# A layer of attention and routed experts on one core: products of three float32r passes become one fp32 matmul each

## The chip, the cores and the metric

The kernel runs on one core of one Trainium2 chip. The metric is the device time of the whole program in microseconds; less is better. It is given as the median of three runs.

## The reference

For 8 sequences of 512 rows of 128 numbers (4096 rows in all), everything in fp32:

```python
xn = layernorm(x)
s = attn(xn)                # RMS norm, q, k, v; 16 heads of 64; windows of 128 keys, causal,
                            # and 32 rows per sequence chosen by a scorer as keys for all; w_out; + xn
g = silu(ffn(xn))           # shared: (silu(xn @ sg) * (xn @ su)) @ sd, 1024 wide
                            # routed: 8 experts, top 2, capacity 640 rows, 512 wide:
                            #   (silu(rows @ rg[e]) * (rows @ ru[e])) @ rd[e], weighted, added
out = x + s * g
```

## The kernel before

It is one program with three stages, one behind the other, each a block of hand-written instruction streams for the five engines. The order on each engine is the order in the code; engines wait for each other by semaphores only. There is no planner: where an instruction stands in its stream was decided by hand.

Many products are done on *split* operands. An fp32 operand is copied to float32r (the high part, slot 0 of a pair), and the rounding error is written as a second float32r tile (the low part, slot 1, by a subtraction). The helper `product` (line 146) then issues three matmuls into one accumulator: high by high, high by low, low by high (lines 148 to 150). All other matmuls (down projections, scores, attention times v, output, transposes) take fp32 operands as they are.

**Stage 1** (lines 162 to 611), a loop over the 8 sequences (*batches*). VectorE does the layer norm in four parts (ln_a to ln_d), with GpSimd's power in between (norm_help); TensorE turns the rows (turn_rows, line 565), ScalarE copies them to xnT (line 512) and again to the high part of xnT2 (513), and VectorE makes the low part (468) at the head of its body, before route_d of the batch before. TensorE then does the router's nine-column matmuls (583) and, in 8 steps j of 128 hidden columns, gate and up (up_gate, 546 and 548: two products of 512 columns), with the down part of the step before (557) behind them. ScalarE takes silu of the gate (520), VectorE multiplies (455); a bank is used again two steps later. Between the steps VectorE's plan (lines 469 to 483) places the routing of this batch and the layer norm of the next: ln_a behind step 2, ln_b behind 3, ln_c behind 4, ln_d behind 5. GpSimd scatters each batch's rows to the experts' rows in DRAM by 8 indirect DMAs (309), as soon as route_d has given the places. The weights of the shared part are split by ScalarE (530) and VectorE (462, 463; half of it behind step 0 of batch 0), those of the first two experts at the end of the stage (536 to 537, 498 to 499).

**Stage 2** (614 to 969), a loop over 8 experts e, buffers i = e mod 2. SP loads rows and weights two experts ahead. TensorE turns the rows of the next expert (922); ScalarE copies them to the high part of xgT2 (717, 718), VectorE makes the low part (756) behind steps 2 and 3. Eight steps of two products of 320 columns (930, 932), down of the expert before (941: 20 fp32 matmuls). GpSimd splits the attention's weights (split_attention) and each expert's gate and up weights (split_expert, which waits for the load and for TensorE's last use); SP's next load into the unsplit buffer waits for that split (we_low, 663). Beside the steps of experts 6 and 7 the 32 chosen rows of each sequence are found: a scan on VectorE (794), picks and transposes on TensorE (880, 889, 897), and their keys by fp32 matmuls of 256 columns with the unsplit wk (908).

**Stage 3** (972 to 1525), a loop over 8 sequences b and 4 groups g of four heads, 32 *steps*. In a step TensorE does the scores of four tiles of 128 rows (1074), between them the values of the step before (values_local 1092, values_global 1102), then the projections of the next step (project: m 0 to 3 are q and k with 512 columns, 4 and 5 are v with 256) mixed with the turns of the probabilities (1122), and in step g = 0 the output of the sequence before (1131). VectorE masks the scores and takes the greatest (mask_scores 1234; the scores of tile w + 1 go into the same banks when it has read those of tile w), makes the low part of the chosen keys' turned probabilities (global_low, 1264) between the masks of tiles 0 and 1, the low part of the next sequence's hTs (low_part, 1224) behind the mask of tile 1 in g = 3, and empties the projections' banks. ScalarE does the exponentials (1391) and copies the turned probabilities (1409); GpSimd multiplies them with the reciprocals (1478), spreads the chosen values over a block-diagonal tile (1463) and splits it (1468, 1470), and gathers the experts' outputs (1487).

## Time and profile before

| | us |
|---|---|
| median of 3 runs | 846.79 |
| lowest and highest run | 846.5, 848.58 |
| span of the profiled execution | 846.3 |
| TensorE busy in it | 798.3 (94%) |
| TensorE, chain of waits: share by line, products (lines 148, 149, 150) | 7%, 6%, 6% |
| instructions in it | 22006 |

Times are microseconds from the start of the span. PE is TensorE's matmul, PEld its weight load, DVE VectorE, ACT ScalarE, POOL GpSimd, SP the sync engine. A matmul's record runs from its start to the last result, so records of a stream overlap: the distance between starts is what one costs. Both float32r and fp32 operands are shown as f32 in a matmul's row. Lines 148 to 150 are the helper's, so its rows are told apart by the tiles.

### The profile page before, as it was taken

To read this page: it belongs to the slowest core of one execution; us is meant where nothing else is said; L and a number is where in the kernel's file an instruction comes from. 1 tells how busy PE (TensorE), PEld (TensorE's weight loads), DVE (VectorE), ACT (ScalarE), POOL (GpSimd) and SP (SyncE) were. 2 spreads that over 40 slices of the span, in tenths; PEclk is the share of its full clock that TensorE was granted. 3 is DMA by queue.
4 is the path that set the end of the run, shared out by engine and by line. 5 is a ranking of instruction groups with operands and counts; after the bars stand their busy time and mean duration, and the time that the engine had idled before them with its cause. 6 is when DMAs were issued, how large, how long until landed. Compare 5 with 4: busy or idle time off the path is not lost.

```text
span 846.3 us, 22006 instructions
## 1 busy us (share of the span) xinstructions
PE 798.3 (94%) x7150; PEld 673.2 (80%) x7150; DVE 532.4 (63%) x2141; ACT 448.5 (53%) x1465; POOL 471.2 (56%) x632
## 2 busy tenths in 40 slices
PE   4998999995999999999999999999999999999996
PEld 3877777784999886778878878878878878877875
DVE  4766666662434644676686686686686686686574
ACT  3322222322433334786676676676676677677573
POOL 4356556556232502777576576576577577577572
PEclk9999999997999999999999999999999999999999
DMA  8011001603133301000010010000010000000000
GB/s 248 17 35 38 32 30 37 211 26 96 39 112 124 98 17 29 11 18 2 10 30 12 9 28 12 9 28 12 9 28 12 9 28 12 9 24 18 10 30 26
DMA packets 43532, 33.61 MB, mean 40 GB/s; under 512 B 3936, under 2 KB 38752, under 8 KB 43488
## 3 DMA queue, kind: packets, MB, share of 16 engines
q1 hardware_dynamic: 38336, 24.13, 9.3%
q0 software_dynamic: 4096, 8.40, 3.3%
q8 instruction: 25, 0.41, 0.2%
q10 hardware_dynamic: 1056, 0.52, 0.2%
q14 instruction: 19, 0.16, 0.1%
HBM read 20.98 MB, written 12.06 MB: 39 GB/s over the span
## 4 chain that ended last, share of the span: by engine, by line
PE 48%; DVE 4%; ACT 4%; issue 3%; POOL 1%; DVEq 0%; ACTq 0%; POOLq 0%
PE bank L1074 10%; PE bank L1122 7%; PE bank L148 7%; PE bank L1131 6%; PE bank L150 6%; PE bank L149 6%; PE bank L1092 4%; ACT ex L1391 3%; DVE sm L1234 2%; ACT oT L1402 1%; DVE pTg L1264 1%; PE bank L1145 1%; DVE nmx L1234 0%; DVE late L1273 0%; PE bank L1200 0%
## 5 line engine op out<-in xcount | busy, mean ns | idle before, releaser
L1391 ACT ACTIVATE ex<-sm,nmx 128x160 f32<-128x160 f32 x512 | 212.8, 417 | 71.5 <-DVE nmx L1234 45.8
L1478 POOL TENSOR_TENSOR prob<-ex,rec 128x512 f32<-128x512 f32 x128 | 133.0, 1039 | 143.5 <-DVE rec L1243 143.5
L1234 DVE CUSTOM_DVE_ANT_0 sm<-bank,maskb 128x160 f32<-128x160 f32 x512 | 134.6, 319 | 72.8 <-PE bank L1074 65.1
L1074 PE MATMUL bank<-kT,qT 64*128 64x160 f32 x1024 | 125.6, 326 | 0.5
L1409 ACT ACTIVATE pT<-bank 128x512 f32<-128x512 f32 x128 | 73.3, 591 | 87.8 <-PE bank L1122 87.6
L1074 PEld LDWEIGHTS bank<-kT,qT 64*128 64x128 f32 x1024 | 90.2, 185 | 35.8 <-issue 18.0
L520 ACT ACTIVATE sil<-bank 128x512 f32<-128x512 f32 x64 | 38.2, 597 | 123.3 <-PE bank L150 123.3
L1391 ACT ACTIVATION_READ_ACCUMULATOR ex<-sm,nmx 128x1 f32 x512 | 96.1, 188 | 0.0
L557 PEld LDWEIGHTS bank<-wsd,acts 128*128 128x128 f32 x512 | 64.5, 193 | 23.3 <-DVE acts L455 21.4
L557 PE MATMUL bank<-wsd,acts 128*128 128x128 f32 x512 | 71.0, 282 | 12.0 <-DVE acts L455 11.8
L1122 PE MATMUL bank<-ident,prob 128*128 128x128 f32 x512 | 76.9, 273 | 1.0 <-ACT pT L1409 1.0
L1257 DVE COPY vv<-bank 128x512 f32<-128x512 f32 x64 | 43.7, 683 | 49.0 <-PE bank L150 48.9
L1487 POOL DMA_INDIRECT g_st<-eo_dram,gd x64 | 62.6, 978 | 20.9 <-issue 12.5
L1092 PE MATMUL bank<-pT,vv 128*32 128x128 f32 x2048 | 69.0, 276 | 0.3 <-ACT pT L1409 0.3
L1122 PEld LDWEIGHTS bank<-ident,prob 128*128 128x128 f32 x512 | 60.7, 140 | 10.0 <-issue 1.0
L843 DVE TENSOR_TENSOR acte<-sile,bank 128x320 f32<-128x320 f32 x64 | 30.7, 481 | 58.5 <-ACT sile L732 58.3
L309 POOL DMA_INDIRECT xg_dram<-xn_sc,dest_st x56 | 54.7, 976 | 20.0 <-issue 20.0
L455 DVE TENSOR_TENSOR acts<-sil,bank 128x512 f32<-128x512 f32 x64 | 43.9, 686 | 31.5 <-ACT sil L520 28.8
L1092 PEld LDWEIGHTS bank<-pT,vv 128*32 128x32 f32 x2048 | 52.1, 109 | 11.2 <-issue 10.6
L1131 PEld LDWEIGHTS bank<-wo,oT 128*128 128x128 f32 x448 | 51.1, 192 | 3.5 <-ACT oT L1402 3.5
L1131 PE MATMUL bank<-wo,oT 128*128 128x128 f32 x448 | 53.0, 277 | 0.4
L1478 POOL TENSOR_TENSOR probg<-ex,rec 128x128 f32<-128x128 f32 x128 | 51.1, 399 | 0.0
(229 smaller groups left out, 1850.3 us busy)
## 6 DMA issues: line engine op xcount, KB each, us to landing
xg_dram<-zeros SPq DMA_DIRECT2D x1, 2560.0 KB, 15.0
xgr<-xg_dram SPq DMA_DIRECT2D x8, 320.0 KB, 3.5
eo_dram<-late SPq DMA_DIRECT2D x8, 320.0 KB, 2.6
x_st<-in_L_attn_x SPq DMA_DIRECT2D x8, 256.0 KB, 2.8
wge<-in_L_ffn_rg SPq DMA_DIRECT2D x8, 256.0 KB, 3.6
wue<-in_L_ffn_ru SPq DMA_DIRECT2D x8, 256.0 KB, 3.7
wde<-in_L_ffn_rd SPq DMA_DIRECT2D x8, 256.0 KB, 2.9
x_fin<-in_L_attn_x SPq DMA_DIRECT2D x8, 256.0 KB, 2.9
```

What stands on the lines that cost most here:

```text
L148: pe.matmul(o, a[0], b[0], start=not more, stop=False, skip_group_check=more)
L309: pool.indirect_dma_start(out=xg_dram, out_offset=bass.IndirectOffsetOnAxis(ap=to[:, k, w:w + 1], axis=0), in_=rows[:, w, :], in_offset=No ...
L557: i = pe.matmul(down[:, w * D:(w + 1) * D], acts[:, j % 2, w * P:(w + 1) * P], wsd[:, j, :], start=(j == 0 and w == 0), stop=(j == SB - 1) ...
L1074: t = pe.matmul(o[:, blk * KEYS:(blk + 1) * KEYS], qT[par][r0:r0 + 64, blk, w * P:(w + 1) * P], kT[par][r0:r0 + 64, blk, w, :], start=True ...
L1092: pe.matmul(ob[f][32 * c:32 * c + 32, w * P:(w + 1) * P], vv[par][:, w, v0:v0 + 32], pT[:, w, c, :], start=(w == 0), stop=False, skip_grou ...
L1122: t = pe.transpose(o[:, c * P:(c + 1) * P], src, ident[:])
L1131: t = pe.matmul(ob[0][:, w * D:(w + 1) * D], oT[:, g, f, w * P:(w + 1) * P], wo[:, g, f, :], start=(g + f == 0), stop=(g == G - 1 and f == 1))
L1234: t = dve.tensor_tensor_reduce(out=sm[w % 2][:, c0 + c, :], in0=o[:, c * KEYS:(c + 1) * KEYS], in1=maskb[:, w, :], scale=-1.0, scalar=BIG, ...
L1391: t = act.activation(ex[w % 2][:, c, :], sm[w % 2][:, c, :], ACT.Exp, bias=nmx[w % 2][:, c:c + 1], scale=-1.0, accum_out=ssum[w % 2][:, c: ...
L1409: act.activation(dst, o[:], ACT.Copy).then_inc(turn_evac, 1)
L1478: t = pool.tensor_tensor(dst[:, w, :, :], ex[w % 2][:, :, k0:k1], rec[w % 2][:].unsqueeze(2).to_broadcast([P, HG, k1 - k0]), ALU.mult)
L1487: pool.indirect_dma_start(out=g_st[:, k, w, :], out_offset=None, in_=eo_dram, in_offset=bass.IndirectOffsetOnAxis(ap=gd[:, k, w:w + 1], ax ...
```

## The change

Each product becomes one matmul on the unsplit fp32 operands. The split tiles (wsg2, wsu2, xnT2, wge2, wue2, wq2, wk2, wv2, xgT2, the low halves of hTs, pTg and vgbd) go, with every instruction that filled them and the semaphores between. ScalarE still copies xnT, xgT, pTg and hTs once. SP's load of an expert's gate and up weights waits for TensorE's last use of the buffer (egu_done), and TensorE waits for the load (wgu_loaded). wq and wk are kept for the whole program. In the first batch of stage 1 TensorE waits for the shared weights' load instead of their split. The order of the streams is else the same. The diff, without declarations that only follow from this:

```diff
@@ -455,17 +442,7 @@
 
-                def low_parts(f):
-
-                    dve.wait_ge(ws_high, 2)
-                    cols = slice(f * FS // 2, (f + 1) * FS // 2)
-                    dve.tensor_tensor(wsg2[:, 1, cols], wsg[:, cols], wsg2[:, 0, cols], ALU.subtract)
-                    dve.tensor_tensor(wsu2[:, 1, cols], wsu[:, cols], wsu2[:, 0, cols], ALU.subtract).then_inc(ws_low, 1)
-
                 def body(b, first=False, last=False):
-                    dve.wait_ge(xnT_ready, b * 1 + 1)
-                    dve.wait_ge(xnT_high, b * 1 + 1)
-                    dve.tensor_tensor(xnT2[:, 1, :], xnT[:], xnT2[:, 0, :], ALU.subtract).then_inc(xnT_low, 1)
                     if last:
@@ -510,7 +480,6 @@
                     act.activation(xnT[:], tx[0][:], ACT.Copy).then_inc(xnT_ready, 1)
-                    act.activation(xnT2[:, 0, :], tx[0][:], ACT.Copy).then_inc(xnT_high, 1)
                     if not first:
@@ -525,16 +494,9 @@
                                    zeros[:].unsqueeze(1).to_broadcast([P, W, D])).then_inc(eo_stored[k], DMA)
-                act.wait_ge(wffn_loaded, 2 * DMA)
-                for w2, w_sb in ((wsg2, wsg), (wsu2, wsu)):
-                    act.activation(w2[:, 0, :], w_sb[:], ACT.Copy).then_inc(ws_high, 1)
                 body(0, first=True)
...
                     body(b)
-                act.wait_ge(we_loaded, 4 * DMA)
-                for i in range(2):
-                    act.activation(wge2[i][:, 0, :], wge[i][:], ACT.Copy)
-                    act.activation(wue2[i][:, 0, :], wue[i][:], ACT.Copy).then_inc(we_high, 1)
                 save_shared(B - 1)
@@ -542,10 +504,9 @@
                     wait(pe, silu_done, n - 1)
-                    x2 = [xnT2[:, k, :] for k in range(2)]
-                    product(pe, gate[j % 2][:], [wsg2[:, k, j * P:(j + 1) * P] for k in range(2)], x2)
+                    pe.matmul(gate[j % 2][:], wsg[:, j * P:(j + 1) * P], xnT[:], start=True, stop=True)
                     wait(pe, act_ready, n - 1)
-                    product(pe, up[j % 2][:], [wsu2[:, k, j * P:(j + 1) * P] for k in range(2)], x2).then_inc(gu_done, 1)
+                    pe.matmul(up[j % 2][:], wsu[:, j * P:(j + 1) * P], xnT[:], start=True, stop=True).then_inc(gu_done, 1)
 
@@ -582,10 +543,9 @@
                     i.then_inc(lg_done, 1)
-                    pe.wait_ge(xnT_low, b * 1 + 1)
+                    if first:
+                        pe.wait_ge(wffn_loaded, 2 * DMA)
                     for j in range(SB):
-                        if first and j % (SB // 2) == 0:
-                            pe.wait_ge(ws_low, 2 * j // SB + 1)
                         up_gate(b, j)
@@ -660,7 +618,7 @@
                         load_rows(sp, e, i)
-                        sp.wait_ge(we_low, e)
+                        sp.wait_ge(egu_done, (e - 1) * STEPS)
                         sp.dma_start(wge[i][:], rg[bass.ds(e, 1)].rearrange("a d f -> d (a f)")).then_inc(wgu_loaded[i], DMA)
@@ -672,35 +630,7 @@
             def _(pool):
-                def split_attention(k):
-                    w_sb, w2 = ((wq, wq2), (wk, wk2), (wv, wv2))[k]
-                    pool.tensor_copy(w2[:, 0, :], w_sb[:]).then_inc(wsplit, 1)
-                    pool.wait_ge(wsplit, 2 * k + 1)
-                    pool.tensor_tensor(w2[:, 1, :], w_sb[:], w2[:, 0, :], ALU.subtract).then_inc(wsplit, 1)
-
-                def split_expert(r, i):
-
-                    e = r * 2 + i
-                    pool.wait_ge(wgu_loaded[i], r * 2 * DMA)
-                    pool.wait_ge(egu_done, (e - 1) * STEPS)
-                    settle(pool)
-                    pool.tensor_copy(wge2[i][:, 0, :], wge[i][:])
-                    pool.tensor_copy(wue2[i][:, 0, :], wue[i][:]).then_inc(we_high, 1)
-                    pool.wait_ge(we_high, e + 1)
-                    pool.tensor_tensor(wge2[i][:, 1, :], wge[i][:], wge2[i][:, 0, :], ALU.subtract)
-                    pool.tensor_tensor(wue2[i][:, 1, :], wue[i][:], wue2[i][:, 0, :], ALU.subtract).then_inc(we_low, 1)
-
-                pool.wait_ge(wattn_loaded, 3 * DMA)
-                split_attention(0)
-                split_attention(1)
-                with pool.Fori(0, E // 2 - 1) as r:
-                    for i in range(2):
-                        split_expert(r + 1, i)
-                split_attention(2)
-
-                pool.tensor_copy(hTs[:, 0, :], hT_all[:, 0, :]).then_inc(hts_high, 1)
-                pool.wait_ge(hts_high, 1)
-                pool.tensor_tensor(hTs[:, 1, :], hT_all[:, 0, :], hTs[:, 0, :], ALU.subtract).then_inc(hts_low, 1)
+                pool.tensor_copy(hTs[:], hT_all[:, 0, :]).then_inc(hts_ready, 1)
 
@@ -711,11 +641,11 @@
 
-                def turned_high(e, i):
+                def turned(e, i):
 
                     act.wait_ge(xt_done, e + 1)
-                    act.activation(xgT2[i][:, 0, 0:512], tb[0][:], ACT.Copy).then_inc(xgT_high, 1)
-                    act.activation(xgT2[i][:, 0, 512:CAP], tb[1][:, 0:CAP - 512], ACT.Copy).then_inc(xgT_high, 1)
+                    act.activation(xgT[i][:, 0:512], tb[0][:], ACT.Copy).then_inc(xgT_ready, 1)
+                    act.activation(xgT[i][:, 512:CAP], tb[1][:, 0:CAP - 512], ACT.Copy).then_inc(xgT_ready, 1)
 
@@ -749,13 +679,6 @@
             def _(dve):
-                def turned_low(e, i, k):
-
-                    dve.wait_ge(xgT_high, e * 2 + k + 1)
-                    c0, c1 = 512 * k, min(512 * k + 512, CAP)
-                    dve.tensor_tensor(xgT2[i][:, 1, c0:c1], tb[k][:, 0:c1 - c0], xgT2[i][:, 0, c0:c1],
-                                      ALU.subtract).then_inc(xgT_ready, 1)
-
                 BH = B // 2
@@ -926,10 +845,10 @@
                     wait(pe, esilu_done, n - 1)
-                    x2 = [xgT2[i][:, k, h * HALF:(h + 1) * HALF] for k in range(2)]
-                    product(pe, gate[h][:, 0:HALF], [wge2[i][:, k, j * P:(j + 1) * P] for k in range(2)], x2)
+                    rows = xgT[i][:, h * HALF:(h + 1) * HALF]
+                    pe.matmul(gate[h][:, 0:HALF], wge[i][:, j * P:(j + 1) * P], rows, start=True, stop=True)
                     wait(pe, eact_ready, n - 1)
-                    product(pe, up[h][:, 0:HALF], [wue2[i][:, k, j * P:(j + 1) * P] for k in range(2)], x2)\
+                    pe.matmul(up[h][:, 0:HALF], wue[i][:, j * P:(j + 1) * P], rows, start=True, stop=True)\
                         .then_inc(egu_done, 1)
@@ -946,7 +865,7 @@
                         pe.wait_ge(xgT_ready, e * 2 + 1)
-                        pe.wait_ge(we_low, e + 1)
+                        pe.wait_ge(wgu_loaded[i], r * (2 * DMA) + 2 * DMA)
                         for s in range(STEPS):
@@ -1043,20 +961,18 @@
                     if g == 0 and some[0] == 0:
-                        pe.wait_ge(hts_low, b * 1 + 1)
+                        pe.wait_ge(hts_ready, b * 1 + 1)
                     for m in some:
...
                         if m < 4:
-                            w2, blk = (wq2, wk2)[m // 2], 2 * g + m % 2
-                            t = product(pe, o[:], [w2[:, k, blk * P:(blk + 1) * P] for k in range(2)],
-                                        [hTs[:, k, :] for k in range(2)])
+                            w_sb, blk = (wq, wk)[m // 2], 2 * g + m % 2
+                            t = pe.matmul(o[:], w_sb[:, blk * P:(blk + 1) * P], hTs[:], start=True, stop=True)
                         else:
...
                                 u = 2 * (m - 4) + w
-                                t = product(pe, o[:, w * HG * HD:(w + 1) * HG * HD],
-                                            [hTs[:, k, u * P:(u + 1) * P] for k in range(2)],
-                                            [wv2[:, k, g * HG * HD:(g + 1) * HG * HD] for k in range(2)])
+                                t = pe.matmul(o[:, w * HG * HD:(w + 1) * HG * HD], hTs[:, u * P:(u + 1) * P],
+                                              wv[:, g * HG * HD:(g + 1) * HG * HD], start=True, stop=True)
                         t.then_inc(a_done, 1)
@@ -1095,12 +1011,11 @@
                     i, par = b * G + g, g % 2
-                    pe.wait_ge(pTg_low, i + 1)
+                    pe.wait_ge(turn_evac, i * TURNS + TURNS)
                     pe.wait_ge(vgbd_ready, i + 1)
                     for f in range(2):
-                        cols = slice(f * P, (f + 1) * P)
-                        product(pe, ob[f][:], [vgbd[par][:, k, cols] for k in range(2)], [pTg[:, k, :] for k in range(2)],
-                                more=True).then_inc(pv_done, 1)
+                        pe.matmul(ob[f][:], vgbd[par][:, f, :, :].rearrange("p c d -> p (c d)"), pTg[:],
+                                  start=False, stop=True, skip_group_check=True).then_inc(pv_done, 1)
 
@@ -1218,11 +1131,6 @@
             def _(dve):
-                def low_part(b):
-
-                    dve.wait_ge(hts_high, b * 1 + 1)
-                    dve.tensor_tensor(hTs[:, 1, :], hT_all[:, b, :], hTs[:, 0, :], ALU.subtract).then_inc(hts_low, 1)
-
                 def mask_scores(b, g, w):
@@ -1256,12 +1164,6 @@
                         t.then_inc(a_evac, 1)
-
-                def global_low(b, g):
-
-                    i = b * G + g
-                    dve.wait_ge(turn_evac, i * TURNS + TURNS)
-                    dve.tensor_tensor(pTg[:, 1, :], tb[g % 2][:], pTg[:, 0, :], ALU.subtract).then_inc(pTg_low, 1)
 
@@ -1392,10 +1289,10 @@
 
-                def high_part(b):
+                def next_rows(b):
 
                     wait(act, a_done, b * (G * USES))
-                    act.activation(hTs[:, 0, :], hT_all[:, b, :], ACT.Copy).then_inc(hts_high, 1)
+                    act.activation(hTs[:], hT_all[:, b, :], ACT.Copy).then_inc(hts_ready, 1)
 
@@ -1459,15 +1356,8 @@
                     v = vg_all[:, b, g * HD:(g + 1) * HD].rearrange("p (f d) -> p f d", f=2)
-                    wait(pool, vgbd_ready, i)
-                    pool.tensor_tensor(vgd[:], v.unsqueeze(2).to_broadcast([P, 2, HG, 32]),
-                                       own[:].unsqueeze(1).to_broadcast([P, 2, HG, 32]), ALU.mult).then_inc(vg_own, 1)
-                    pool.wait_ge(vg_own, i + 1)
-                    flat = vgd[:].rearrange("p f c d -> p (f c d)")
-                    settle(pool)
-                    pool.tensor_copy(vgbd[par][:, 0, :], flat).then_inc(vg_high, 1)
-                    pool.wait_ge(vg_high, i + 1)
-                    pool.tensor_tensor(vgbd[par][:, 1, :], flat, vgbd[par][:, 0, :], ALU.subtract).then_inc(vgbd_ready, 1)
+                    pool.tensor_tensor(vgbd[par][:], v.unsqueeze(2).to_broadcast([P, 2, HG, 32]),
+                                       own[:].unsqueeze(1).to_broadcast([P, 2, HG, 32]), ALU.mult).then_inc(vgbd_ready, 1)
 
```

## Rows read from the trace of the kernel before

**Rows 1.** The page, busy time of each engine (us, share of the span, instructions).
```profile
PE 798.3 (94%) x7150; PEld 673.2 (80%) x7150; DVE 532.4 (63%) x2141; ACT 448.5 (53%) x1465; POOL 471.2 (56%) x632
```

**Rows 2.** Stretches: length, busy us of each engine (instructions), PEclk, DMA share, GB/s.
```profile
53.02:56.53 3.51, 3.51 (x12) 3.19 (x13) 2.38 (x9) 0.00 (x0) 0.97 (x1) 0.51 0.00 0
...
177.16:205.56 28.40, 19.48 (x123) 16.83 (x123) 12.34 (x45) 7.42 (x14) 15.65 (x18) 0.90 0.20 61
...
331.70:846.00 514.30, 506.25 (x5164) 414.51 (x5160) 350.38 (x1475) 346.73 (x1264) 328.22 (x463) 1.00 0.06 17
```

**Rows 3.** Matmuls by line and shape: xcount | busy, mean ns | idle before.
```profile
L148 PE MATMUL bank<-wv,hTs 128*128 128x256 f32 x128 | 41.5, 324 | 0.1
...
L148 PE MATMUL bank<-xnT,wsg 128*128 128x512 f32 x64 | 31.3, 489 | 0.0
...
L148 PE MATMUL bank<-xgT,wge 128*128 128x320 f32 x64 | 22.1, 346 | 1.4 <-DVE xgT L756 1.4
```

**Rows 4.** Timeline of TensorE, stage 1: start us, length us, engine line operation.
```profile
131.84 0.40 PE L149 MATMUL bank<-xnT,wsg 128*128 128x512 f32 x1
...
133.00 0.60 PE L572 MATMUL bank<-ident,h_st 128*128 128x128 f32 x4
```

**Rows 5.** Timeline of TensorE, stage 2, products of 320 columns.
```profile
213.93 0.31 PE L148 MATMUL bank<-xgT,wge 128*128 128x320 f32 x1
...
214.81 0.31 PE L148 MATMUL bank<-xgT,wge 128*128 128x320 f32 x1
```

**Rows 6.** Timeline of TensorE, stage 3, products of 256 columns.
```profile
611.01 0.28 PE L149 MATMUL bank<-wv,hTs 128*128 128x256 f32 x1
...
611.59 0.60 PE L1122 MATMUL bank<-ident,prob 128*128 128x128 f32 x4
```

**Rows 7.** Line 908, fp32 matmuls of 256 columns: durations ns min/median/max.
```profile
L908 PE MATMUL bank<-hgT,wk x16: 378/379/483, 311.9 to 316.5; 128*128 128x256 f32 x16
```

**Rows 8.** Timeline of TensorE, stage 2, fp32 matmuls in a run.
```profile
314.88 1.99 PE L908 MATMUL bank<-hgT,wk 128*128 128x256 f32 x8 [0.15 <-ACT kg_all L722]
316.71 4.63 PE L941 MATMUL bank<-wde,acte 128*128 128x128 f32 x40
```

**Rows 9.** Timeline, start of stage 1.
```profile
9.53 1.09 PE L565 MATMUL bank<-ident,xn_st 128*128 128x128 f32 x4 [9.53 <-DVE xn_st L386]
...
12.12 1.04 ACT L530 ACTIVATE wsu<-wsu 128x1024 fp32r<-128x1024 f32 x1
...
14.71 0.68 DVE L468 TENSOR_TENSOR xnT<-xnT 128x512 fp32r<-128x512 f32 x1
...
15.44 0.80 PE L148 MATMUL bank<-xnT,wsg 128*128 128x512 f32 x1
```

**Rows 10.** Timeline of TensorE, a wait in the middle of a batch of stage 1.
```profile
98.36 0.39 PE L150 MATMUL bank<-xnT,wsu 128*128 128x512 f32 x1
100.33 1.16 PE L557 MATMUL bank<-wsd,acts 128*128 128x128 f32 x8 [1.58 <-DVE acts L455]
```

**Rows 11.** Timeline of VectorE in the same stretch.
```profile
98.00 0.16 DVE L345 TENSOR_TENSOR t<-yv 128x4 f32<-128x4 f32 x1 [2.28 <-POOL yv L280]
```

**Rows 12.** Timeline, from stage 1 to stage 2.
```profile
205.56 1.30 PE L922 MATMUL bank<-ident,xgr 128*128 128x128 f32 x5 [7.52 <-PEq L1528]
...
208.28 0.64 PE L148 MATMUL bank<-xgT,wge 128*128 128x320 f32 x1 [1.41 <-DVE xgT L756]
```

**Rows 13.** Timeline of TensorE, stage 2, expert 6.
```profile
293.54 0.63 PE L880 MATMUL bank<-ident,sel 8*128 8x8 f32 x8 [1.67 <-DVE sel L794]
```

**Rows 14.** The page, DMA issues: count, KB each, us from issue to landing.
```profile
wge<-in_L_ffn_rg SPq DMA_DIRECT2D x8, 256.0 KB, 3.6
```

**Rows 15.** Timeline of TensorE, stage 3, the scores of tiles 0 and 2.
```profile
435.35 0.81 PE L1074 MATMUL bank<-kT,qT 64*128 64x160 f32 x8
...
439.18 1.24 PE L1074 MATMUL bank<-kT,qT 64*128 64x160 f32 x8
```

**Rows 16.** Timeline of VectorE, stage 3, between the scores of tiles 0 and 1.
```profile
437.29 0.69 DVE L1264 TENSOR_TENSOR pTg<-bank,pTg 128x512 fp32r<-128x512 f32 x1
```

More of the change, by code:

```diff
@@ L104, in recurrent_layer @@
         wv = sb("wv", [D, H * HD])
-        wq2, wk2, wv2 = (sb(f"w{c}2", [D, 2, H * HD], F32R) for c in "qkv")
+        wq = sb("wq", [D, H * HD])
+        wk = sb("wk", [D, H * HD])
         wo = sb("wo", [P, G, 2, D])
@@ L142, in recurrent_layer @@
         scattered = sem("scattered")
-        hts_high, hts_low = sem("hts_high"), sem("hts_low")
+        hts_ready = sem("hts_ready")
         consts = sem("consts")
-        def product(pe, o, a, b, more=False):
-            pe.matmul(o, a[0], b[0], start=not more, stop=False, skip_group_check=more)
-            pe.matmul(o, a[0], b[1], start=False, stop=False, skip_group_check=more)
-            return pe.matmul(o, a[1], b[0], start=False, stop=True, skip_group_check=more)
         def load_rows(sp, e, i):
@@ L479, in body @@
                             silu_up(b, j)
-                        if first and j == 0:
-                            low_parts(1)
                         for part in plan.get(j, []):
@@ L562, in turn_rows @@
                     pe.wait_ge(xn_ready, b * 1 + 1)
-                    wait(pe, xnT_high, b * 1)
+                    wait(pe, xnT_ready, b * 1)
                     for w in range(W):
@@ L619, in sem @@
                 return s2.enter_context(nc.semaphore(name))
-            xgT2 = [sb(f"xgT2{i}", [D, 2, CAP], F32R) for i in range(2)]
+            xgT = [sb(f"xgT{i}", [D, CAP]) for i in range(2)]
             acte = [sb(f"acte{i}", [P, RB, CAP]) for i in range(2)]
@@ L637, in stage2 @@
             assert E - 4 == NG // 8
-            wgu_loaded = [sem(f"wgu_loaded{i}") for i in range(2)]
-            xgT_high = sem("xgT_high")
             xt_done, xgT_ready, egu_done, esilu_done = sem("xt_done"), sem("xgT_ready"), sem("egu_done"), sem("esilu_done")
@@ L739, in body @@
                                 save_keys(1)
-                turned_high(0, 0)
+                turned(0, 0)
                 body(0, first=True)
@@ L844, in body @@
                                               ALU.mult).then_inc(eact_ready, 1)
-                            if s in (2, 3) and not (last and i == 1):
-                                turned_low(e + 1, 1 - i, s - 2)
                             if isinstance(r, int):
@@ L853, in body @@
                                 strike(r, i)
-                for k in range(2):
-                    turned_low(0, 0, k)
                 body(0)
@@ L985, in stage3 @@
             vv = [sb(f"vv{i}", [P, W, HG * HD]) for i in range(2)]
-            vgd = sb("vgd", [P, 2, HG, 32])
-            vgbd = [sb(f"vgbd{i}", [P, 2, 2 * HG * 32], F32R) for i in range(2)]
+            vgbd = [sb(f"vgbd{i}", [P, 2, HG, 32]) for i in range(2)]
             sm = [sb(f"sm{i}", [P, HG, KEYS]) for i in range(2)]
@@ L995, in stage3 @@
             pT = sb("pT", [P, W, HG, P])
-            pTg = sb("pTg", [P, 2, S], F32R)
+            pTg = sb("pTg", [P, S])
             oT = sb("oT", [P, G, 2, S])
@@ L1318, in step @@
                     mask_scores(b, g, 0)
-                    if not fresh:
-                        global_low(b if g else b - 1, (g - 1) % G)
                     for part in parts[0]:
@@ L1323, in step @@
                     mask_scores(b, g, 1)
-                    if g == G - 1 and not last:
-                        low_part(b + 1)
                     for part in parts[1]:
@@ L1407, in save_turned @@
                         o = tb[(g + u) % 2]
-                        dst = pT[:, u, :, :].rearrange("p c q -> p (c q)") if u < W else pTg[:, 0, :]
+                        dst = pT[:, u, :, :].rearrange("p c q -> p (c q)") if u < W else pTg[:]
                         act.activation(dst, o[:], ACT.Copy).then_inc(turn_evac, 1)
```

34 lines of the change are left out of this document (9 added, 25 removed).

## The prediction

> **What bounds the kernel.** I read the busy shares first: TensorE is busy 94% of the span, VectorE 63%, GpSimd 56%, ScalarE 53% [rows 1]. The three stretches say where that holds. Stage 3 is 514.30 us of 846.3 with TensorE busy 506.25, and the last batch of stage 1 with the gap behind it is 28.40 us with only 19.48 busy [rows 2]. So in stage 3 what TensorE does is the time, but for short waits, and at the end of stage 1 something else is. A busy share says nothing of how fast an engine works, since records overlap; so I price matmuls by the distance from one start to the next, not by their mean length.
>
> **The price of a product.** Before, a product is three float32r records. Six starts of 512-column records span 131.84 to 133.00, five distances, so 0.232 us each [rows 4] and 0.696 a product. With 320 columns it is 213.93 to 214.81 over six records, 0.147 each [rows 5], 0.440 a product. With 256 columns it is 611.01 to 611.59 over five, 0.116 each [rows 6], 0.348 a product. That is about one column per cycle of 2.4 GHz and some 0.01 to 0.02 on top.
>
> After, a product is one fp32 matmul. What does that cost? Line 908 is such a matmul already, unsplit, 256 columns. It issues 8 matmuls (four m, two k), and the trace has 16 records [rows 7]: an fp32 matmul is two records. The last eight take 1.99 us in all; less the first one's 0.483, the seven others take 0.215 each [rows 7, 8]. So one record runs 256 columns in 0.215 to 0.216, which is two cycles per column (0.2133) and 0.003 on top. The fp32 matmul takes four cycles per column where the three passes take three. For 128 columns the forty records of line 941 give (4.63 - 0.27)/39 = 0.11 each, in line with it [rows 8].
>
> Carried to the widths of the change, by two cycles per column and 0.003: 512 columns 2 x 0.4297 = 0.859; 320 columns 2 x 0.2697 = 0.539; 256 columns 2 x 0.216 = 0.432. No fp32 record of 512 columns is in the trace. Its bounds are 0.232 (the float32r record of that width) and 0.464 (twice that); I take 0.430, by the 256-column row, which is the nearest in kind, and the 160-column records of the scores are fp32 too.
>
> Counts [rows 3]: 64 first passes of each shape stand for 64 products. 512 columns: gate and up of the shared part (128), q and k (128), the chosen values (64), in all 320. 320 columns: gate and up of the experts, 128. 256 columns: v, 128. **Added on TensorE:** 320 x 0.163 = 52.2, 128 x 0.099 = 12.7, 128 x 0.084 = 10.8, sum 75.7 us. By stage: 20.9 in stage 1, 12.7 in stage 2, 31.3 + 10.8 = 42.1 in stage 3.
>
> A page says more than this row. The Trainium skill's "FP8 and Floating Point Precision", TensorE Precision Notes, has true fp32 as four passes, high and low of each operand with each other. If each of the four cost what a float32r record costs here, the products would be 0.928, 0.588 and 0.464 and the sum 108 us instead of 76. Line 908's records at 0.216 speak for a pair that shares its overhead, so the 76 stays.
>
> **What the change takes away.** The splits run on ScalarE, VectorE and GpSimd. They are worth only what TensorE waits for them.
>
> *Start.* The transposes end at 9.53 + 1.09 = 10.62, but ScalarE still splits the shared weights until 12.12 + 1.04 = 13.16 before it copies their result; then VectorE's low part ends at 14.71 + 0.68 = 15.39 and the first product starts at 15.44 [rows 9]. Without splits the copy goes 2.5 earlier at most, and the nine-column matmuls of line 583 stand before the first product as they do now. I take 2.1 back, between 1.5 and 2.5.
>
> *Stage 1, batches 1 to 6.* TensorE stops once per batch (one stands here for six): the last pass of step 5 starts at 98.36, the next matmul at 100.33, so 1.97 against a distance of 0.232, a wait of 1.74 [rows 10]. It is for the acts of step 4, which in VectorE's queue stand behind the layer norm of the next batch, and that waits for GpSimd's power, 2.28 us [rows 11], queued behind eight scatters. That chain starts from route_d at the head of the batch. Up to there TensorE gets 11 products x 0.163 = 1.8 us more to do, and route_d no longer stands behind the low part of xnT. So the wait is covered: 6 x 1.74 = 10.4 back. If only half were covered it would be 5. In batch 1 the granted clock fell to 0.51 (1.2 of 2.4 GHz) for 3.51 us behind this wait [rows 2], half of that lost, 1.75; without the wait I expect it not to fall.
>
> *Last batch of stage 1.* TensorE idles 7.52 us before the first transpose of stage 2 [rows 12]; that waits for the scatters of batches 6 and 7, one after the other on GpSimd, which start with route_d of batch 6 at the head of the last batch, and for the loads behind them. The 16 products' 2.6 us more lie inside that idle time, and the chain starts some 0.7 us earlier, by the low part (0.68 [rows 9]) that stood before route_d: 3.3 back. Stage 1 in sum: 20.9 - 2.1 - 10.4 - 1.75 - 3.3 = **+3.3**.
>
> *Stage 2.* The first product waits 1.41 for VectorE's low part [rows 12]; ScalarE's copy remains, so 0.7 back. The 1.67 us wait for the scan in expert 6 [rows 13] shrinks by the low part ahead of the scan and by two steps' longer products, 0.6. The small waits for one step's answer get 0.1 to 0.2 us of cover each, I take an estimate of 1.4 for all eight experts (0.5 to 3). SP's weight loads now wait for TensorE's last use of the buffer instead of GpSimd's split, and TensorE waits for the load itself. Nothing: between the two lies one whole expert, 16 products x 0.539 and the 4.63 of the down part [rows 8], some 13 us, against 3.6 for a load [rows 14]. Without that cover it would be 3.6 for each of six experts. Behind that wait in SP's queue stand the load of the down weights and the store of two experts before, both of which wait for later work of TensorE anyway. Sum 12.7 - 2.7 = **+10.0**.
>
> *Stage 3.* The eight records of scores take 0.81 us where nothing waits and 1.24 for tile 2: 0.43 lost [rows 15]. VectorE has the low part of pTg (0.69) between the masks of tiles 0 and 1 [rows 16]; without it the mask of tile 1 starts when its scores are there. In one step of four something else (a reciprocal) stays in that place, and in one the loss is small; I take 0.33 on average, 31 steps: 10.2. The first projections and the first step, where TensorE waits for VectorE to empty a bank (0.69 for 512 columns [rows 16], and its round trip, against a product of 0.696 and then 0.859), give an estimate of 1.2: eight such places by 0.15. Small waits of that kind in the batches: 0.3 each, 2.2. The wait in the scores of tile 1 is a round trip and stays. GpSimd's two splits of the values are off the path. At the very end one longer pair adds 0.3, which is in the sum. 42.1 - 13.6 = **+28.5**.
>
> Sum: 3.3 + 10.0 + 28.5 = 41.8. The profiled execution has a span of 846.3, 0.5 under the median of 846.79 that I predict against: 846.3 + 41.8 = **888 us**. About 0.3% (2.5 us) is what a measurement of this kernel can tell from no change.
>
> **Rivals.**
> A: *The waits stay.* They are latencies and move along with TensorE; only the start and the idle end of stage 1 give back (5.4), and the rest of 75.7 is paid: 846.3 + 70.3 = 917. For it: the waits are round trips in part. Against it: one of the waits begins behind GpSimd, another behind a VectorE instruction that goes.
> B: *More comes back.* If TensorE's slack in stage 3 (514.3 - 506.3 = 8.0 [rows 2], and as much again that lies inside groups, like the 0.43 of [rows 15]) were used up too, stage 3 gives 24 instead of 13.6 and stage 2 another 2: 876.
> C: *Faster.* The place is the fp32 record of 512 or 320 columns. If it took one cycle per column as float32r does, a product would be 2 x 0.232 or 2 x 0.147, the 256-column one as measured: -74.2 - 18.7 + 10.8 = -82, and 764; if the whole matmul were a single record of 0.232, 0.147 and 0.116, -216 and 630. It decides from a record of 0.364 us down: there 320 x (0.728 - 0.696) + 23.5 equals the 34 that come back. Against it is line 908, with two cycles at 256 columns; nothing in the trace shows why 512 should be cheaper.
> D: *No change*, because another engine sets the pace: 846. Against it is 506 of 514 us busy.
>
> The Trainium skill's "TensorE: Matmul & The Clock Gate", Back-to-back issue gap, gives a matmul a gap of N/2.4 + 2.5 ns by its columns alone. That speaks for the far end of C: one gap of 0.216 for a product of 512 columns, and about 623 us. The trace does not agree for fp32: a matmul of 256 columns on line 908, by that rule 0.109, takes two gaps of 0.216.
>
> **Numbers.** The forecast gets 0.81, A 0.08, B 0.06, C 0.03, D 0.02. The range goes from B to short of A, with stage 1's half cover and the bounds of the small waits: 875 to 907. Faster 0.03, same 0.02, slower 0.95.
>
> **What would show it.** The gate, up, q, k and v matmuls: two records each, starts 0.43 apart at 512 columns, 0.27 at 320, 0.216 at 256. No stop of 1.7 us behind step 5 in stage 1, no fall of the clock near 53 us, the first product near 13.3. TensorE's idle time before stage 2 some 3 us shorter, stage 2 starting about 3 us later. Scores of tile 2 near 0.85. A batch of stage 3 about 3.6 us longer (4 x (6 x 0.163 + 4 x 0.084) = 5.3 less 1.6). A record spacing other than 0.43 would make the prediction wrong, and so would a new wait of TensorE on weights or rows in stage 2.

## The result, and the profile after

The kernel after took **876.91 us** (874.69 to 880.06, four runs) against 847.68 for the kernel before: ratio 1.035, interval 1.032 to 1.038. The forecast was 888 with a range of 875 to 907. The direction and the range held, and so did the main of the mechanism (a price paid on TensorE, part of it returned by waits that go); the size was 11 us too high. The profiled executions have spans of 873.3 and 846.3, so +27.0 where the sum said +41.8. All figures by stage come from these two. The profiled one of the kernel after is among its two quicker runs (875.15; the medians differ by 29.2).

The page of the kernel after, busy time and the granted clock in 40 slices, and its longest waits of TensorE (waiting line, releaser: us in all, times, longest):

```profile
PE 847.0 (97%) x6574; PEld 599.2 (69%) x6574; DVE 498.0 (57%) x2070; ACT 444.5 (51%) x1451; POOL 399.9 (46%) x537
...
PEclk9999999998999999999999999999999999999999
```
```profile
PE bank L526 <- DVE xn_st L373: 9.3, 1, 9.3
PE bank L841 <- PEq L1418: 4.1, 1, 4.1
PE bank L1058 <- ACT oT L1299: 2.2, 2, 1.8
PE bank L970 <- PEq L1418: 1.7, 1, 1.7
...
PE bank L544 <- ACT xnT L482: 0.7, 1, 0.7
PE bank L849 <- ACT xgT L647: 0.7, 1, 0.7
...
PE bank L518 <- DVE acts L442: 0.5, 1, 0.5
```

The same view of the kernel before:

```profile
PE bank L557 <- DVE acts L455: 11.8, 13, 2.0
...
PE bank L922 <- PEq L1528: 7.5, 1, 7.5
PE bank L583 <- ACT xnT L512: 3.1, 1, 3.1
...
PE bank L880 <- DVE sel L794: 1.7, 1, 1.7
...
PE bank L148 <- DVE xgT L756: 1.4, 1, 1.4
```

TensorE is busy 97% against 94% [rows 1], and the other engines have less to do. The wait for the acts of stage 1 went from 11.8 us in 13 places to 0.5 in one, the one ahead of stage 2 from 7.5 to 4.1, and the one for the scan (`sel`) is no longer in the list. No new wait of TensorE on weights or rows appeared.

**The fp32 product.** Timeline of TensorE in the kernel after, stage 1:

```profile
131.31 1.02 PE L509 MATMUL bank<-xnT,wsu 128*128 128x512 f32 x2
132.17 0.60 PE L533 MATMUL bank<-ident,h_st 128*128 128x128 f32 x4
132.60 1.02 PE L507 MATMUL bank<-xnT,wsg 128*128 128x512 f32 x2
133.46 1.02 PE L509 MATMUL bank<-xnT,wsu 128*128 128x512 f32 x2
134.32 0.94 PE L518 MATMUL bank<-wsd,acts 128*128 128x128 f32 x7
```

Each product is two records, and 132.60, 133.46 and 134.32 are 0.86 apart (0.859 forecast). For 320 columns, the same view in stage 2:

```profile
294.82 0.70 PE L851 MATMUL bank<-xgT,wue 128*128 128x320 f32 x2
295.36 0.70 PE L849 MATMUL bank<-xgT,wge 128*128 128x320 f32 x2
...
296.43 0.70 PE L849 MATMUL bank<-xgT,wge 128*128 128x320 f32 x2
```

294.82 to 296.43 is three products, 0.537 each (0.539 forecast), and 256 columns gave 0.433 (0.432). So the added 75.7 us stand, and 75.7 - 27.0 = **48.7 us came back** instead of 34 (46.5 by the medians).

**Where it came back.** Stretches of the kernel after, cut at the first product (it starts at 12.85, the cut is 0.05 behind it), the first transposition of stage 2 and the first projection of stage 3 (length, busy us of each engine, granted clock, DMA share, GB/s), and under them those of before:

```profile
12.90:204.17 191.27, 185.48 (x925) 120.72 (x926) 111.36 (x503) 46.63 (x79) 100.83 (x120) 1.00 0.20 64
204.17:327.29 123.12, 119.84 (x710) 95.65 (x711) 44.31 (x93) 41.59 (x101) 0.61 (x2) 0.98 0.25 74
327.29:873.30 546.01, 538.84 (x4928) 380.36 (x4928) 337.80 (x1447) 353.15 (x1269) 292.28 (x400) 1.00 0.06 17
```
```profile
15.44:205.56 190.12, 169.69 (x1053) 144.32 (x1054) 119.31 (x516) 52.02 (x90) 99.32 (x116) 0.98 0.19 61
205.56:323.00 117.44, 110.97 (x839) 106.40 (x839) 50.94 (x109) 41.00 (x101) 34.93 (x33) 0.95 0.25 77
323.00:846.30 523.30, 514.77 (x5248) 419.98 (x5248) 355.46 (x1486) 349.98 (x1269) 328.59 (x464) 1.00 0.06 17
```

| part | added | length, after less before | came back | forecast |
|---|---|---|---|---|
| start | 0 | -2.5 | 2.5 | 2.1 |
| stage 1 | 20.9 | +1.2 | 19.7 | 15.5 |
| stage 2 | 12.7 | +5.7 | 7.0 | 2.7 |
| stage 3 | 42.1 | +22.7 | 19.4 | 13.6 |

Of the signs that the prediction named, two came out otherwise: stage 2 began 1.4 us earlier (204.2 against 205.6) and not 3 later, and a batch of stage 3 grew by 2.7 (63.83 to 66.51) and not 3.6.

The clock is part of it. Three stretches of before, and one of after, in which the granted clock was 0.5 (1.2 of 2.4 GHz; each row gives length, busy us of the engines as above, clock, DMA share, GB/s):

```profile
53.10:56.50 3.40, 3.40 (x12) 3.11 (x13) 2.37 (x9) 0.00 (x0) 0.89 (x1) 0.51 0.00 0
199.90:213.50 13.60, 6.53 (x26) 6.11 (x27) 1.86 (x4) 2.19 (x6) 6.81 (x5) 0.50 0.37 116
295.40:298.90 3.50, 3.50 (x15) 3.50 (x15) 2.70 (x6) 1.19 (x3) 0.00 (x0) 0.51 0.00 0
```
```profile
203.60:210.40 6.80, 5.54 (x13) 3.68 (x14) 0.49 (x1) 1.20 (x3) 0.61 (x1) 0.51 0.17 49
```

Before, each of the three falls came while or after TensorE had waited (for the acts, for the scatters, for the scan). After, two of the three are gone, and the third is half as long. The forecast had seen the first alone.

### The profile page after: what moved, and what is told of

Read it like the earlier page. It is cut to its first block, busy times and chain, and to the rows that moved or that the text cites. A ratio compares the mean times of both kernels' runs of the same rounds, so it can differ in the third digit from the quotient of the medians.

```text
span 873.3 us, 20535 instructions
## 1 busy us (share of the span) xinstructions
PE 847.0 (97%) x6574; PEld 599.2 (69%) x6574; DVE 498.0 (57%) x2070; ACT 444.5 (51%) x1451; POOL 399.9 (46%) x537
## 4 chain that ended last, share of the span: by engine, by line
PE 61%; ACT 1%; DVE 1%; issue 0%; DVEq 0%
PE bank L970 13%; PE bank L990 12%; PE bank L1035 8%; PE bank L1008 7%; PE bank L1017 7%; PE bank L974 6%; PE bank L1044 6%; PE bank L1058 1%; PE bank L1113 0%; ACT ex L1288 0%; ACT pT L1306 0%; DVE sm L1142 0%; ACT oT L1299 0%; DVE late L1208 0%; DVE late L1204 0%
## 5 line engine op out<-in xcount | busy, mean ns | idle before, releaser
L1306 ACT ACTIVATE pT<-bank 128x512 f32<-128x512 f32 x128 | 75.6, 592 | 115.5 <-PE bank L1035 115.5
L990 PE MATMUL bank<-kT,qT 64*128 64x160 f32 x1024 | 117.3, 324 | 0.0
L990 PEld LDWEIGHTS bank<-kT,qT 64*128 64x128 f32 x1024 | 85.2, 186 | 44.9 <-issue 34.1
L1035 PEld LDWEIGHTS bank<-ident,prob 128*128 128x128 f32 x512 | 63.2, 141 | 35.4 <-issue 29.5
L518 PE MATMUL bank<-wsd,acts 128*128 128x128 f32 x512 | 68.3, 276 | 1.1 <-DVE acts L442 0.5
L1350 POOL COPY kT<-kg_all 128x256 f32 (+1 forms) x32 | 12.8, 401 | 122.7 <-POOLq L1418 122.5
L507 PE MATMUL bank<-xnT,wsg 128*128 128x512 f32 x128 | 67.8, 611 | 0.0
L509 PE MATMUL bank<-xnT,wsu 128*128 128x512 f32 x128 | 65.9, 597 | 0.0
L974 PE MATMUL bank<-wv,hTs 128*128 128x256 f32 x256 | 65.9, 381 | 0.0
L970 PE MATMUL bank<-hTs,wq 128*128 128x512 f32 x128 | 63.7, 619 | 1.7 <-PEq L1418 1.7
```

The lines of the kernel that those rows point to most:

```text
L507: pe.matmul(gate[j % 2][:], wsg[:, j * P:(j + 1) * P], xnT[:], start=True, stop=True)
L509: pe.matmul(up[j % 2][:], wsu[:, j * P:(j + 1) * P], xnT[:], start=True, stop=True).then_inc(gu_done, 1)
L518: i = pe.matmul(down[:, w * D:(w + 1) * D], acts[:, j % 2, w * P:(w + 1) * P], wsd[:, j, :], start=(j == 0 and w == 0), stop=(j == SB - 1) ...
L970: t = pe.matmul(o[:], w_sb[:, blk * P:(blk + 1) * P], hTs[:], start=True, stop=True)
L974: t = pe.matmul(o[:, w * HG * HD:(w + 1) * HG * HD], hTs[:, u * P:(u + 1) * P], wv[:, g * HG * HD:(g + 1) * HG * HD], start=True, stop=True)
L990: t = pe.matmul(o[:, blk * KEYS:(blk + 1) * KEYS], qT[par][r0:r0 + 64, blk, w * P:(w + 1) * P], kT[par][r0:r0 + 64, blk, w, :], start=True ...
```

## The experiments

**1. The price alone.** The kernel before with all splits and all waits for them; only the three passes become one fp32 matmul, of the high parts.

```
 def product(...):
-    pe.matmul(o, a[0], b[0], ...)
-    pe.matmul(o, a[0], b[1], ...)
-    return pe.matmul(o, a[1], b[0], ...)
+    return pe.matmul(o, a[0].bitcast(F32), b[0].bitcast(F32), start=not more, stop=True, ...)
```

> The kernel before with every split and every wait kept; only the three passes of a product become one fp32 matmul, which reads the high parts as fp32 (so the output is that of rounded operands). Theory: the price is 75.7 us, and longer products cover part of what TensorE waited for: in stage 1 six waits of 1.7 and the fall of the clock (12), 2.6 at its end, some 5 in stage 2 and 5 in stage 3; the waits behind VectorE's low parts stay. So 895 to 900. Rival, all of the return comes from the work that is gone: 918 to 922. Rival, all of it comes from cover: as the changed kernel, 877.

Measured 892.05 against 848.14, ratio 1.0525 (1.051 to 1.054), span 890.4, 3 us under the lower end of what was expected, since more is covered. So of 75.7 us only 44.1 arrive with every split still there: **31.6 us are cover**, waits that a longer product hides without any split going. The rest, 890.4 - 873.3 = **17.1 us, is relief**, what the removed splits are worth on top. The same marks in this run (14.92, 208.89, 334.02) give it by part:

| part | cover | relief |
|---|---|---|
| start | 0.5 | 2.1 |
| stage 1 | 17.1 | 2.6 |
| stage 2 | 5.0 | 2.0 |
| stage 3 | 9.0 | 10.4 |

Two rows need care. The 0.5 at the start is no cover, as it lies ahead of every product: in the seven traces of kernels that keep the start of before (this one among them) the first product comes between 14.4 and 15.4, in the four with the new start between 12.5 and 12.9, and the means are 2.05 apart. And this run has a fall of the clock from 872.0 to 875.4, in stage 3, which neither kernel of the comparison has; without its 1.7 us stage 3 would be 10.7 of cover and 8.7 of relief.

Its waits of TensorE say what was covered in stages 1 and 2:

```profile
PE bank L920 <- PEq L1526: 5.2, 1, 5.2
...
PE bank L878 <- DVE sel L792: 0.6, 1, 0.6
...
PE bank L555 <- DVE acts L453: 0.5, 1, 0.5
```

The acts' 11.8 us are at 0.5 already, the scan's 1.7 at 0.6. A batch of stage 1 is 23.26 us here, 23.20 in the kernel after and 22.83 before.

**2. One split put back.** The kernel after, with VectorE's low part of `pTg` again between the masks of tiles 0 and 1, into a buffer that nothing reads, and TensorE's turn waiting for it.

```
+                        if u == 1:
+                            wait(pe, pTg_low, i)
...
+                    dve.tensor_tensor(pTl[:], tb[g % 2][:], pTg[:], ALU.subtract).then_inc(pTg_low, 1)
...
                     mask_scores(b, g, 0)
+                    if not fresh:
+                        global_low(b if g else b - 1, (g - 1) % G)
```

> The changed kernel with the low part of pTg put back on VectorE between the masks of tiles 0 and 1, written to a scratch tile. Theory: the scores of tile 2 wait again, 0.3 to 0.4 us in 31 steps, so 10 to 12 us over the changed kernel: 887. Rival, the waits went because the products are longer: 877, no change to the changed kernel; TensorE's matmuls are all fp32 in both.

Measured 887.32, ratio 1.0468 (1.045 to 1.049). VectorE's timeline and TensorE's in one step of this kernel, both cut:

```profile
464.04 0.32 DVE L1145 CUSTOM_DVE_ANT_0 sm<-bank,maskb 128x160 f32<-128x160 f32 x1
...
464.29 0.69 DVE L1175 TENSOR_TENSOR pTl<-bank,pTg 128x512 f32<-128x512 f32 x1
464.89 0.68 DVE L1181 TENSOR_TENSOR late<-g_st 128x512 f32<-128x512 f32 x1
465.49 0.32 DVE L1145 CUSTOM_DVE_ANT_0 sm<-bank,maskb 128x160 f32<-128x160 f32 x1
```
```profile
464.10 1.13 PE L991 MATMUL bank<-kT,qT 64*128 64x160 f32 x8
465.16 1.08 PE L1009 MATMUL bank<-pT,vv 128*32 128x128 f32 x32
466.17 1.24 PE L991 MATMUL bank<-kT,qT 64*128 64x160 f32 x8
467.34 1.98 PE L1018 MATMUL bank<-pTg,vgbd 128*128 128x512 f32 x4
```

And TensorE in a step of the kernel after:

```profile
462.25 1.13 PE L990 MATMUL bank<-kT,qT 64*128 64x160 f32 x8
463.31 1.08 PE L1008 MATMUL bank<-pT,vv 128*32 128x128 f32 x32
464.32 0.88 PE L990 MATMUL bank<-kT,qT 64*128 64x160 f32 x8
465.13 1.98 PE L1017 MATMUL bank<-pTg,vgbd 128*128 128x512 f32 x4
```

The low part pushes the masks of tile 1 back, and the scores of tile 2, which need a bank that those masks empty, take 1.17 from their start to the next group (466.17 to 467.34) instead of 0.81 (464.32 to 465.13). With this one instruction per step back, the four steps of a batch are 22.34, 14.93, 15.40 and 15.20, in sum 67.87, the same as in experiment 1; in the kernel after they are 21.98 and three times 14.84, 66.50. So in a steady batch the relief of stage 3 is this one instruction, 1.37 a batch, and none of the others. (This run too has a late fall of the clock, 866.9 to 870.3, so its 887.32 holds some 1.7 us that are not the instruction's.)

**3. The change in stage 1 alone** (the other stages as before, so no diff of its own).

> The kernel before with the change made in stage 1 alone (shared part in one fp32 matmul per product, its splits gone); stages 2 and 3 keep three passes. Theory: in stage 1 nearly all of the 20.9 us comes back (start, waits behind step 5, clock, idle end), so stage 2 starts about 1.4 us earlier than before: 844 to 847. Rival, the stages are not independent or the price is paid in full: 855 to 867.

Measured 847.14 (ten runs), ratio 0.9986 (0.998 to 0.9996). Batches of stage 1 took 23.20, and stage 3 began at 320.8 instead of 323.0; of these 2.2 us 0.1 was left in the span. 1.7 of the difference is a fall of the clock from 828.6 to 832.0, in stage 3, which the kernel before has not in its trace. Stage 1 by itself is thus free, no more.

**4. The relief alone.** The kernel before with its three passes, but the low parts of `xnT`, `xgT`, `hTs` and `pTg` are not computed: a product is high by high and twice the low part of the operand that keeps one (the weights, or the chosen values) by high. The first line below repeats the operand that has only a high part, so a[1] or b[1] stands for it.

```
+            a, b = (a, b * 2) if len(b) == 1 else (a * 2, b)
...
-            pe.matmul(o, a[0], b[1], start=False, stop=False, skip_group_check=more)
-            return pe.matmul(o, a[1], b[0], start=False, stop=True, skip_group_check=more)
+            pe.matmul(o, a[1], b[1], start=False, stop=False, skip_group_check=more)
+            return pe.matmul(o, a[1], b[1], start=False, stop=True, skip_group_check=more)
...
-                    dve.tensor_tensor(xnT2[:, 1, :], xnT[:], xnT2[:, 0, :], ALU.subtract).then_inc(xnT_low, 1)
...
```

> The kernel before with three float32r passes per product, but without the low parts of xnT, xgT, hTs and pTg (VectorE's four subtractions in the loops; a product is high by high and then twice the low part of the other operand by high, so the low part of the activations is left out). The splits of weights and of the chosen values stay. Theory: with the subtractions gone stage 3 gets back what it got in the changed kernel, 1.37 us per batch or some 11; stage 1, where the wait hangs on GpSimd's scatters, gets only the 0.7 per batch by which route_d moves, 5; stage 2 some 2. So 828 to 832. Rival, the return of stage 3 needs the longer products too: 840 or more.

Measured 828.86, ratio 0.979 (0.977 to 0.981), span 826.2, 20.1 under the kernel before. A batch of stage 1 is 21.82 (1.0 less), one of stage 3 62.6 (1.2 less). In stage 1 the same waits can be hidden by longer products (2.2) or shortened by earlier work (1.0), and the kernel after is paid for them once: that is why its relief there is small.

**5. The low part moved.** If one VectorE instruction costs 1.37 a batch where it stands, the kernel before could keep it elsewhere, behind the masks of tile 1.

```
                     mask_scores(b, g, 0)
-                    if not fresh:
-                        global_low(b if g else b - 1, (g - 1) % G)
...
                     mask_scores(b, g, 1)
+                    if not fresh:
+                        global_low(b if g else b - 1, (g - 1) % G)
```

> The kernel before, complete, with one call moved: VectorE makes the low part of pTg behind the mask of tile 1 instead of ahead of it. Theory: the scores of tile 2 no longer wait for it, and the values product, which needs it, comes behind the scores of tile 2 and waits at most 0.1 to 0.2 us: 1.0 per batch back, 838 to 841. Rival, the wait only moves from the scores to the values product: 846 to 850.

Missed: 854.6, ratio 1.009 (1.007 to 1.011), and a batch took 64.9, 1.05 *more* than before. In three steps of four the scores of tile 2 did fall to 0.81, but in the same steps those of tile 3 rose from 0.74 to 0.86, 0.86 and 1.23, so that all scores of a batch together gained 0.17. And these waits of TensorE grew (before: L1131 none in the list, L1122 1.0 in 3 places):

```profile
PE bank L1131 <- ACT oT L1402: 4.6, 7, 0.7
PE bank L1122 <- ACT pT L1409: 2.9, 15, 0.6
```

The chosen values' product does not wait for the low part: counted from the first scores of a step, it starts at 4.63 in the second step of a batch, 4.72 before. What comes later is the mask of tile 2, which now stands behind the low part: in that step it starts at 5.26 instead of 4.78, the exponentials of tile 2 on ScalarE at 7.02 instead of 6.51, and ScalarE's copy of the values product (oT), which stands behind them in its stream, at 8.69 instead of 8.18. The output products and the turns wait for copies of that stream. Removing an instruction and moving it are different edits. Two more kernels carried this move. With the layer norm of stage 1 one step later as well:

> As the kernel before with the low part of pTg moved, and in stage 1 the layer norm's parts ln_b, ln_c and ln_d one step later in VectorE's plan. Theory: the acts of step 4 no longer stand behind GpSimd's power, so the wait of 1.7 us in six batches shrinks to 0.5 or less and the clock does not fall near 53 us: 828 to 833. Rival, the acts of the next step wait instead: as with the low part moved alone.

855.43, ratio 1.011 (1.008 to 1.013), as its rival had it: the stage-1 wait moved to the end of the batch, and the clock fell at 107.0 and 130.9. With the fp32 products in stage 1 instead:

> The change in stage 1 alone, and in stage 3 (three passes) the low part of pTg moved behind the mask of tile 1. Theory: the two add up: 836 to 840. Rival: no gain over the change in stage 1 alone, 847.

853.33, ratio 1.008 (1.006 to 1.010), above the 836 to 840 expected and above its rival's 847: stage 1 as in experiment 3, stage 3 as in this one.

**6. The stage-1 wait without the change.** The kernel before, complete, with its order changed: the part of the routing that starts the chain earlier, the layer norm one step later, and TensorE's turn of the next rows behind the down part.

```
-                        plan = {0: [save_scaled, route_a], 1: [route_b], 2: [ln_a], 3: [ln_b], 4: [ln_c], 5: [ln_d],
-                                6: [route_c]}
+                        plan = {0: [save_scaled, route_a], 1: [route_b], 2: [ln_a], 3: [route_c], 4: [ln_b], 5: [ln_c],
+                                6: [ln_d]}
...
-                        if j == SB - 1 and not last:
-                            turn_rows(b + 1)
                         if j >= 1:
                             down_part(b, j - 1)
+                        if j == SB - 1 and not last:
+                            turn_rows(b + 1)
```

> The kernel before, complete and with three passes, with stage 1's streams in another order: ln_b, ln_c and ln_d one step later, route_c in the gap behind step 3, and TensorE turns the next rows behind the down part of step 6 instead of ahead of it. Theory: what the longer fp32 products covered was this wait, and it can go without them: a batch of 21.3 us instead of 22.84, the clock does not fall, 834 to 839. Rival, the wait is a chain through GpSimd that only moves to the head of the next batch: 845 to 849.

Measured **839.29** (839.12 to 839.78) against 847.54, ratio 0.990 (0.989 to 0.992): it beats both kernels. Its waits of TensorE:

```profile
PE bank L922 <- PEq L1528: 8.2, 1, 8.2
PE bank L148 <- DVE xnT L468: 2.5, 6, 0.4
...
PE bank L557 <- DVE acts L455: 1.3, 3, 0.5
```

The 11.8 us of waits for the acts are 1.3, a batch is 21.7 instead of 22.8, and the fall of the clock near 53 us is gone. In exchange 2.5 us are waited for the low part of `xnT`, and the wait ahead of stage 2 is 8.2 instead of 7.5. Which of the three moves does it was not run apart; the layer norm one step later alone, in the kernel with 855.43 above, left the wait.

**7. The change where its relief is largest.** Only the chosen values' product in fp32, its low parts gone; everything else as before, and then the same on top of experiment 6.

> The kernel before with one part of the change: in stage 3 the product of the chosen keys' probabilities with their values becomes one fp32 matmul, its low parts on VectorE and GpSimd go; all other products keep three passes. Price 64 x 0.163 = 10.4; back come the 1.37 us per batch that the low part of pTg cost (11), so 844 to 848. Rival, the low part of pTg is not what the steps of stage 3 wait for when the other products are short: 855 or more.

> Both at once: stage 1 in the new order with three passes, and the values product of stage 3 in fp32. Theory: the two stages are independent, so the sum of both differences: 832 to 838, under both kernels of the comparison.

The first gave 847.57 over ten runs, ratio 0.9994 (0.998 to 1.001). A batch of stage 3 is 63.47, 0.35 less, which over eight batches is nearly 3 us; but its trace, that of its slowest run, has falls of the clock at 77.6 and 828.6 that the kernel before has not. The relief is there with short products too: scores and local values of a batch, 22.92 before by summed start distances, take 21.52, so 1.4 less, against 1.3 of price. The second gave 838.72, ratio 0.989 (0.987 to 0.991), just over its range and not to be told from experiment 6, and has a fall at 820.2 of its own.

## Why the prediction was right or wrong

*The price of a product* held: 0.859, 0.539 and 0.432 forecast, 0.859, 0.537 and 0.433 measured; the row of 256 columns carried to twice its width. The Trainium skill's "FP8 and Floating Point Precision", TensorE Precision Notes, counts four passes for true fp32. The trace agrees in cycles: 0.4295 for a record of 512 columns is two cycles a column and 0.003, so four for a product. What it does not show is four times the float32r record, 0.232; that rival price, 108 us instead of 76, is out. So is the far end of rival C.

*The start* held: 2.1 forecast, 2.5 in the two profiled executions, and 2.05 in the mean over the kernels with either start (experiment 1).

*Stage 1, batches 1 to 6* was under-sized. The forecast took one wait of 1.74 a batch; a steady batch gave back 2.61 - (23.20 - 22.83) = 2.24. Start distances added up over three batches say where: the up products with the wait behind them went from 7.41 to 6.87, so 1.85 came back there (the wait), and the gate products and down parts together rose by 0.84 where 1.31 was added, so 0.47 came back in small waits. The 13 entries of 11.8 us in the list of waits, two a batch, would have said so. That it is cover and not the shorter queue of VectorE is shown by experiment 1 (23.26 with every split in place). The clock fall near 53 us went as forecast. In the last batch and the gap the 7.5 us became 4.1.

*Stage 2* was the step that failed most for its size: 7.0 instead of 2.7. The scan wait was priced as shrinking by 0.6; all of its 1.7 went, and with it the clock fall that followed (295.4 to 298.9, 3.5 us at half speed, so 1.7), which the forecast had overlooked. The clock also rose again 6.2 us into the stage (210.4) instead of 7.9 (213.5), which is worth some 0.9. The experts' period rose from 12.32 to 13.63 where 16 x 0.099 = 1.58 was added, so 0.27 each came back where the estimate had 1.4 over eight, 0.18 each. In experiment 1 the scan still cost 0.6 and the fall was already gone.

*Stage 3, the low part between the masks* held: 0.33 x 4 = 1.3 a batch forecast, 1.37 measured, and experiment 2 shows that it is this instruction.

*Stage 3, small waits* is the mis-sized term: 0.3 a batch, in fact 5.26 - (67.87 - 63.82) = 1.21 in experiment 1, where nothing but the product's length differs. Over seven batches that is 6.4 us too little and more than the whole miss of stage 3 (5.8). Start distances added up over four batches: q and the chosen values paid their price in full, +1.30 and +1.29 of 1.30; k, v, the transpositions between them and the output product together rose from 26.43 to 27.93, +1.50 where 2.64 was added. So 1.14 of it lies there. These waits are too short to stand as idle time in the list, since a matmul's record reaches past the start of the next. One can be read in the last step of a batch, counted from its first scores: before, the first two v products take 0.85 (11.22 to 12.07) instead of 0.70, because the turn behind them waits for ScalarE's copy of an earlier turn, which ends at 12.02; in experiment 1 that copy ends at 12.01, and the turn comes at 12.93 anyway. The rest stays open.

Rival B's number, 876, was closer than the forecast, but by luck. Its rule was that TensorE's slack in stage 3, its idle 8.0 us and as much again inside groups of matmuls, is used up too, so that stage 3 gives 24; 19.4 came back, and TensorE's idle time in stage 3 went only from 8.5 us (523.30 - 514.77) to 7.2 (546.01 - 538.84), so nearly all of the return lay inside groups. The 4.6 us that B had too much there, stages 1 and 2 gave beyond its sum. A, that waits move along with TensorE, was wrong in every stage, as experiment 1 shows.

## What to carry to other kernels

Price a matmul by the distance between starts, and take the price of another form from a row of that form; then ask separately what the longer work covers and what the removed work frees, with one kernel that has the price alone. Here cover was the larger part, and some of it lay in waits too small for the idle column, so compare each group's summed start distances with its count times the undisturbed one. A wait that a change happens to hide may be had for nothing by a new order (experiment 6), but an instruction that is cheap to remove is not therefore cheap to move (experiment 5): look what stands behind it in its new place.

## What was not expected of the hardware

Apart from the long fall at the change from stage 1 to stage 2, the falls of the clock in these traces last 3.4 us and cost 1.7 us each, and their number differs between runs of one kernel: the kernel after took 874.7 and 875.2 at a mean granted clock of 0.996, and 878.7 and 880.1 at 0.991; experiment 7's first kernel took 843.9 at 0.989, 846.3 and 846.4 at 0.987 and 848.7 at 0.983. The clock also fell late in stage 3 in a kernel whose only edit lay in stage 1 (experiment 3). In the twelve traces every one of these short falls, but for those that began in the last 2 us of a span, began at most 2.1 us behind the end of a wait of TensorE of 1.2 to 2.0 us. The late one is no exception; TensorE in experiment 3, where the clock fell at 828.6, and in the kernel before, where it did not:

```profile
827.41 2.88 PE L1122 MATMUL bank<-wo,oT 128*128 128x128 f32 x17 [1.65 <-ACT oT L1379]
```
```profile
829.09 4.51 PE L1145 MATMUL bank<-wo,oT 128*128 128x128 f32 x38 [1.64 <-ACT oT L1402]
```

So most waits of this length are not followed by a fall, and what decides between them is open.

An fp32 record needs 0.003 us over its columns' two cycles (0.4295 for 512), a float32r record 0.019 over its one (0.232), so fp32 costs 1.23 times three passes and not 1.33.
